# Attention key tiles: waits gathered ahead of the score pair, one signal for each maxima pair

**Trace summary.** How to read it: one execution, slowest core, us unless ns; L and a number is a source line. 1 busy time by engine, 2 the same in 40 slices (tenths; PEclk the granted TensorE clock), 3 DMA queues, 4 the chain that set the end, 5 groups by cost and what they waited for, 6 DMA issues and landing times.

```text
span 944.0 us, 15157 instructions
## 1 busy us (share of the span) xinstructions
PE 890.0 (94%) x4822; PEld 482.4 (51%) x4823; DVE 629.1 (67%) x994; ACT 440.6 (47%) x723; POOL 629.5 (67%) x374
## 2 busy tenths in 40 slices
PE   3787899999989999899999999999999999999998
PEld 2556788877868777533333333333333333332587
DVE  5857655545444667577778687777787777773675
ACT  1552222222223222366666666666666666667300
POOL 4450479743513000199999999999999999999700
PEclk9899999999999999999999999999999999999999
DMA  9986531133361112312121222122322423101472
GB/s 331 320 260 208 197 128 57 45 117 117 113 187 44 46 40 62 86 28 74 46 74 34 63 57 62 46 68 60 103 79 86 110 76 95 35 30 35 124 233 74
DMA packets 128910, 95.59 MB, mean 101 GB/s; under 512 B 33168, under 2 KB 119440, under 8 KB 128848
## 3 DMA queue, kind: packets, MB, share of 16 engines
q1 hardware_dynamic: 121008, 76.44, 27.3%
q0 software_dynamic: 4736, 14.68, 4.7%
q10 hardware_dynamic: 3104, 3.67, 1.1%
HBM read 55.05 MB, written 39.71 MB: 100 GB/s over the span
## 4 chain that ended last, share of the span: by engine, by line
PE 39%; POOL 29%; issue 18%; DVE 3%; DMA 2%; SPq 1%; ACT 1%; POOLq 0%; DVEq 0%; ACTq 0%
POOL big L541 15%; POOL big L546 14%; PE ps_f L1091 10%; PE ps L1112 9%; PE ps_s L1091 4%; PE ps_f L1288 3%; PE ps_s L1288 3%; PE ps L1236 3%; PE ps_f L1098 2%; DMA xt_in<-xd 2%; PE ps L1203 1%; PE ps_s L1222 1%; PE ps_s L1073 1%; ACT big L688 1%; PE ps_f L1213 1%
## 5 line engine op out<-in xcount | busy, mean ns | idle before, releaser
L925 DVE TENSOR_REDUCE mpart<-ps_f 128x2 f32<-128x1024 f32 x240 | 288.4, 1211 | 109.1 <-PE ps_f L1213 102.5
L688 ACT ACTIVATE big<-ps_s 128x1024 f32<-128x1024 f32 x256 | 261.7, 1022 | 123.0 <-PE ps_s L1222 106.2
L541 POOL TENSOR_TENSOR big<-big 128x1024 f32<-128x1024 f32 x128 | 298.8, 2367 | 0.5
L1236 PE MATMUL ps<-big,mid 128*64 128x512 f32 x1024 | 276.1, 617 | 4.1 <-ACT r_eq L663 0.4
L546 POOL TENSOR_TENSOR big<-big 128x1024 f32<-128x1024 f32 x64 | 150.9, 2363 | 114.9 <-ACT big L688 114.7
L1222 PEld LDWEIGHTS ps_s<-QT_r,KT_r 64*128 64x128 f32 x512 | 47.6, 183 | 169.5 <-ACT big L688 149.4
L1222 PE MATMUL ps_s<-QT_r,KT_r 64*128 64x512 f32 x512 | 127.6, 495 | 2.1 <-ACT big L688 0.9
L1236 PEld LDWEIGHTS ps<-big,mid 128*64 128x64 f32 x1024 | 51.5, 134 | 97.5 <-issue 96.5
L1213 PE MATMUL ps_f<-KT_r,QT_r 64*128 64x512 f32 x480 | 95.1, 393 | 0.0
L1091 PE MATMUL ps_f<-big_r,xT_hi 128*128 x232 | 76.8, 412 | 0.0
L1112 PE MATMUL ps<-big_r,wrk_r 128*128 x312 | 62.1, 298 | 6.5 <-issue 3.2
(11 more groups left out here) (160 smaller groups left out, 1293.8 us busy)
## 6 DMA issues: line engine op xcount, KB each, us to landing
qd<-big SPq DMA_DIRECT2D x16, 512.0 KB, 4.0
mid<-qd SPq DMA_DIRECT2D x32, 256.0 KB, 2.9
cd<-big SPq DMA_DIRECT2D x32, 256.0 KB, 2.1
big<-cd SPq DMA_DIRECT2D x14, 512.0 KB, 5.4
xt_in<-xd SPq DMA_DIRECT2D x39, 128.0 KB, 2.0
yd<-wrk SPq DMA_DIRECT2D x39, 128.0 KB, 1.7
big<-L_ffn_expert_gate_up SPq DMA_DIRECT2D x4, 1024.0 KB, 5.9
big<-L_ffn_expert_gate_up POOLq DMA_DIRECT2D x4, 1024.0 KB, 6.3
```

The source lines that it names most:

```text
L541: nc.gpsimd.tensor_tensor(o, o, probs[:, kt, :, :], ALU.add).then_inc(t_add, 1)
L688: nc.scalar.activation(probs[:, kt, :, :], ps_s[:, :].rearrange("p (h q) -> p h q", h=2), ACT.Exp, scale=SCALE).then_inc(t_e, 1)
L925: V.tensor_reduce(mpart[:, v % 2, 4 * qt:4 * qt + 4].rearrange("p (e k) -> p e k", k=2)[:, :, kc], ps_f[kc][:, :].rearrange("p (e k) -> p ...
L1236: last = mm(ps_ctx[e * DV:(e + 1) * DV, :], v_nat[:, lu // 4 % 2, kt, :], probs[:, kt, e, :], start=kt == 0, stop=kt == 7)
```

**Starting point.**

- time, median of three runs: 948.27 us (945.03 to 950.27)
- the profiled execution: 946.16 us, span 944.0 us
- TensorE busy in the span: 890.0 us (94%)
- GpSimd busy in the span: 629.5 us (67%)
- VectorE, ScalarE busy in the span: 629.1 us (67%), 440.6 us (47%)
- 500 to 600 us: TensorE, GpSimd, VectorE, ScalarE busy: 99.12, 97.24, 76.30, 66.49 us
- granted TensorE clock, whole span: 0.991

**Task.**

```python
xn = layernorm(x)                                   # (2, 1024, 256)
q, k, v = split(xn @ W_attn)                        # 16 heads of 16, 4 of 16, 4 of 64
q, k = rope(q), rope(k)
scores = einsum('bkgqd,bkld->bkgql', q, k) / 4      # 4 query heads share a key head
ctx = einsum('bkgql,bkle->bkgqe', softmax(scores), v)
attn = ctx @ W_out + b_out
comb = top-2 of softmax(xn @ gate_w), normalised    # 8 experts
ffn = sum over e of comb[e] * (silu(gate_e) * up_e) @ down_e + the same with the base weights
out = x + attn + ffn
```

**Change tried.** The wait for VectorE's maxima moves from the maxima pair to a place ahead of the score pair, where the wait for the exponential now comes last. The context pair's own wait for its exponential goes, but for the very last one: the score pair emitted before it has waited for the same count. The maxima pair signals once, by two, behind its second multiplication, in place of once behind each.

```diff
                 qt, kc = kt // 2, kt % 2
-                pe.wait_ge(t_red, 16 * v + 2 * kt - 2)
                 for e in range(2):
-                    mm(ps_f[kc][:, e * 512:(e + 1) * 512], QTs[e * ST:(e + 1) * ST, v % 4, qt * P:(qt + 1) * P],
-                       KT[e * ST:(e + 1) * ST, v // 4 % 2, kc * 512:(kc + 1) * 512], start=True, stop=True).then_inc(t_p1, 1)
+                    last = mm(ps_f[kc][:, e * 512:(e + 1) * 512], QTs[e * ST:(e + 1) * ST, v % 4, qt * P:(qt + 1) * P],
+                              KT[e * ST:(e + 1) * ST, v // 4 % 2, kc * 512:(kc + 1) * 512], start=True, stop=True)
+                last.then_inc(t_p1, 2)

             def scores(lu, kt):
+                if lu + 2 < UNITS:
+                    pe.wait_ge(t_red, 16 * (lu + 2) + 2 * kt - 2)
+                if kt == 0:
+                    pe.wait_ge(t_mx[lu % 2], 32 * (lu // 2 + 1))
                 if lu or kt:
                     pe.wait_ge(t_e, 8 * lu + kt)
-                if kt == 0:
-                    pe.wait_ge(t_mx[lu % 2], 32 * (lu // 2 + 1))
                 for e in range(2):
                     last = mm(ps_s[:, e * 512:(e + 1) * 512], KT[e * ST:(e + 1) * ST, lu // 4 % 2, kt * P:(kt + 1) * P],
                               QTs[e * ST:(e + 1) * ST, lu % 4, :], start=True, stop=True)
...
             def weighted(lu, kt):

-                pe.wait_ge(t_e, 8 * lu + kt + 1)
+                if lu == UNITS - 1 and kt == 7:
+                    pe.wait_ge(t_e, 8 * UNITS)
                 if kt == 0:
                     pe.wait_ge(t_v[lu // 4 % 2], lu // 8 * 16 + 16)
```

**Effect.** New time over old: 1.0047, so close to no change.

The changed kernel takes 951.79 us (median of six runs, 948.88 to 953.46) against 946.81 us of the kernel before in the same rounds: a ratio of 1.0047, 95% interval 1.0024 to 1.0070. The prediction was 943.5 us with a range of 939.0 to 949.0.

A forecast was written before the change was run, and what follows sets the result against it. The prediction took GpSimd to bound attention, with TensorE and ScalarE just behind; shorter TensorE tiles would remove about 5 us of GpSimd's 6.4 us of waits, giving 943.5 us, range 939.0 to 949.0.

The forecast's parts named there:

- GpSimd sets the pace, with TensorE and ScalarE just behind it: Attention: most units follow each other on GpSimd at about 15.15 us; it waits only where keys are transposed, 6.4 us in all.
- each TensorE tile with a transpose or the denominators shortens by 0.1 to 0.2 us without the satisfied waits: Attention on TensorE: two such tiles a unit can shrink, 0.2 to 0.4 us a unit, 0.8 to 1.6 us per four units.
- the forecast gain of about 5 us: Attention: most of the 6.4 us that GpSimd waits for exponentials in units transposing new keys goes.
- the score pair still waits for the exponential, so that its tile of 1.67 us does not change: Attention tiles without a transpose: exponential 1.02, signal 0.11, score pair 0.50, signal 0.04 make 1.67 us, unchanged.
- it gets slower if the maxima wait holds the score pair back where VectorE is late: Unit start, behind VectorE's 2.35 us reduction: 0.3 us in each of 32 units, about 958 us; slower by over 0.5%: 0.07.

**Why the prediction was wrong.**

**The main cause.** The changed kernel is slower by 0.47% (951.79 against 946.81 us; ratio 1.0047, 1.0024 to 1.0070) because of how the wait for the exponential is carried. In the loop TensorE multiplies a score pair, ScalarE takes its exponential, and the next score pair has to wait for that; of the waits ahead of a score pair it is the one that ends last. Before the change it rode on the score multiplication itself. After it, it is a separate instruction of 51 ns ahead of the multiplication, which starts 0.03 to 0.04 us later behind each exponential. Turning round the order of the waits alone, with all else of the change kept, brought the time back to 946.64 us (ratio 1.0002 to the kernel before, 0.9988 to 1.0017). Making the exponential's wait separate in the kernel before, with nothing of the change, gave 950.34 us (1.0037, 1.0023 to 1.0050). The Trainium skill, page "Perfetto Trace Analysis", section "Identifying Dependency Chains", says that instructions waiting on multiple engines may have EventSemaphore instructions with the further conditions inserted ahead of them. The trace agrees: 51 ns on the line of the exponential's wait after the change.

**From 0.03 us to the time.** In five of the eight tiles of a unit the score pair follows the exponential directly and starts 0.03 to 0.04 us later. In four of them the tile, from exponential to exponential, grew by as much, from 1.67 us to 1.70 or 1.71. The fifth went only from 1.74 to 1.75 us: there ScalarE has an activation of 0.60 us to do between the two exponentials and is itself the limit. Four tiles of 0.03 to 0.04 us make 0.13 us a unit, and the rows say the same: a unit that transposes keys went from 660.39 - 644.64 = 15.75 us to 664.50 - 648.62 = 15.88 us between starts of the third exponential, a unit without keys from 15.15 to 15.29 us on GpSimd. In 24 units in the middle that made 374.08 - 370.48 = 3.60 us, of 3.78 us in all of attention. The units ahead of these took only 0.03 us longer and those behind them 0.16 us: in most of them GpSimd's additions follow each other with no wait for an exponential, at about 15.1 us a unit before and after.

**The step that GpSimd sets the pace, with TensorE and ScalarE just behind it.** That reading held, but not what was made of it. The loop of TensorE and ScalarE needed about as long for a unit without keys as GpSimd's 15.15 us, and longer for one with keys. The prediction used that nearness in one direction: little to win. It did not ask what happens when the loop gets longer by a tenth of a microsecond: in units without keys GpSimd, which had not waited, then waits too.

**The step that each TensorE tile with a transpose or the denominators shortens by 0.1 to 0.2 us without the satisfied waits.** This was the term that carried the forecast gain of about 5 us, and it measured zero. The tile from third to fourth score pair took 2.26 us before and 2.26 us after, with starts of 0.34 and 0.32 us between its three pairs of multiplications (score, maxima, context) against 0.34 and 0.33. The 0.37 us in which no weights were loaded ahead of the context pair stayed at 0.36: nothing in them was the wait. With the maxima wait put back, but the context pair's wait dropped and the signal single, the kernel took 946.97 us (0.9994, 0.9980 to 1.0007). GpSimd's waits in units that transpose keys, of which most were to go, grew from 6.4 to 8.6 us.

**The step that the score pair still waits for the exponential, so that its tile of 1.67 us does not change.** This is the step that gave the wrong sign. The same wait was counted at the same place, and how it is carried was not looked at; the tile went to 1.70 us. The diff held the hint: a second wait came to each score pair, and the order was turned round.

**The step that it gets slower if the maxima wait holds the score pair back where VectorE is late.** The other side was named with a wrong mechanism. After the change the profile puts 17.3 us of the weight load's idle time down to VectorE, but that comes with the multiplication carrying the maxima's wait: with that wait still ahead of the score pair and only the order turned, the view has no such row and the time was 946.64 us. VectorE was late at the start of a unit, as the prediction said, and TensorE's separate wait for it stood up to 0.83 us in that kernel; but it ended at least 0.77 us before the exponential that the same score pair needed.

**The single signal.** The Trainium skill, page "TensorE: Matmul & The Clock Gate", section "The cost: per-tile semaphore tail", says that the increments serialize when every tile's multiplication makes one, and puts a price of about 26 ns on each. The timelines agree in size: the reduction follows the start of the maxima pair's multiplications by 653.19 - 652.65 = 0.54 us before, and by 653.25 - 652.74 = 0.51 us in the kernel with the single signal, the maxima wait put back and the tile otherwise as before. VectorE has time to spare there, so it is worth nothing in the end.

**What to carry to other kernels.**

Where an instruction has several waits, see which of them it carries itself and which become instructions of their own, and let the one that ends last be the carried one; in this kernel the others were free as long as they were met early. Taking satisfied waits off TensorE was worth nothing here: look for a start that moves. And when two loops run nearly level, ask of each what a few hundredths more on it would do, not only what less would bring.

**What the runs showed of the hardware that was not expected.**

A separate wait that is already met cost nothing ahead of a waiting multiplication (947.23 against 947.45 us with one more such instruction in 224 of the 256 tiles), while one that is met late delays what follows by 0.03 to 0.04 us, less than its own 51 ns. The delay sits between the score pair's weight load, which starts as early as before, to 0.01 us, and its multiplication.

A separate instruction with two waits behaves in two ways. With the exponential as the first of the two (the changed kernel, first key tile of a unit) it shows 51 ns and the tile takes 1.70 us (642.73 to 644.43). With the exponential as the second (the kernel before with the late wait made separate) it shows the waiting inside itself, and the tile takes 1.68 us. The line of that instruction in that run, from 640 to 662 us:

```profile
L1221 PEldq EVENT_SEMAPHORE  x2: 1567/1568/1569, 643.1 to 658.9; - x2
```

Why the second of the two is free was not tried further and stays open.
